# A graph kernel: message scatters eight steps behind the gathers in place of six, and the first loads of the second stage behind its first gathers

## What was changed

`LAG` goes from 6 to 8, so in GpSimd's step k the scatters are those of step k - 8. Eight scatters move from before the last gathers to behind them, and the steps written out ahead of GpSimd's loop become twelve. On SyncE the first steps of the second stage wait for gathers: step 0 for those of edge step 0, steps 2, 3 and 4 for those of edge steps 1, 2 and 3.

```diff
-LAG = 6
+LAG = 8
...
             for n in range(8):
+
+                if n in (0, 2, 3, 4):
+                    sp.wait_ge(got[max(n - 1, 0)], 16 * G)
                 nodes_step(0, n)
...
-            for n in range(8):
+            for n in range(LAG + 4):
                 edges_step(0, n)
-            with pool.Fori(2, SB // 4) as i:
+            with pool.Fori(LAG // 4 + 1, SB // 4) as i:
                 for n in range(4):
                     edges_step(i, n)
```

## What the kernel has to compute

```python
agg = zeros((N, 64)); agg = agg.at[src].add(edge_attr); agg = agg.at[dst].add(edge_attr)
h = relu(concat([x, agg], 1) @ W1 + b1)
x = layernorm(x + h @ W2 + b2)
# second layer: each edge takes the new row of its node dst and adds a message to its node src
q, k, v = per-head products of x with Wq, Wk, Wv
alpha = (q[dst] * k[dst]).sum(-1) / sqrt(16) * (edge_weight * edge_weight_n2)[:, None]
out = segment_sum(alpha[:, :, None] * v[dst], src, N)
x = layernorm(x + out)
```

## The kernel as it stood

| | |
|---|---|
| time, median of 3 | 3111.9 us (3111.34 to 3119.37) |
| profiled execution | 3118.59 us, its span 3116.8 us |
| GpSimd busy | 2347.5 us, 75% of the span |
| TensorE busy | 1563.3 us, 50% |
| VectorE busy | 1973.0 us, 63% |
| first gather of the second stage | 1580.43 us |
| last scatter of the second stage issued | 2905.84 us |
| 1700 to 2900 us: VectorE waits for gathered rows | 305.6 us in 87 waits |
| 1700 to 2900 us: GpSimd waits for landed scatters | 44.1 us in 36 waits |
| 1700 to 2900 us: GpSimd waits for a message | 0.3 us in 1 wait |

### Its profile

The page is one execution under the profiler, slowest core; times in us unless marked ns, Lnnn a source line. Parts: engine busy times, 40 slices in busy tenths (PEclk is TensorE's granted clock), DMA queues, the critical chain, the costliest instruction groups (busy, mean ns, idle before and its releaser), DMA issues. The chain is left out here.

```text
span 3116.8 us, 50681 instructions
## 1 busy us (share of the span) xinstructions
PE 1563.3 (50%) x14858; PEld 1240.2 (40%) x14858; DVE 1973.0 (63%) x5367; ACT 933.9 (30%) x2650; POOL 2347.5 (75%) x1623
## 2 busy tenths in 40 slices
PE   1233333333233323332248888887887788878100
PEld 1233333333222223232235666665655566656100
DVE  2244444444788878886736777767666766667765
ACT  0000000000233333332324444444444444444322
POOL 0478888888888888888867888777777777776644
PEclk6555555555555665555568989888889888888655
DMA  9958888744899999999956666667667766776698
GB/s 388 332 86 192 199 197 188 175 81 66 218 270 271 274 272 278 273 278 294 234 159 187 187 187 187 187 193 200 194 193 206 199 194 194 206 204 174 207 365 323
DMA packets 539657, 678.83 MB, mean 218 GB/s; under 512 B 193758, under 2 KB 409966, under 8 KB 527114
## 3 DMA queue, kind: packets, MB, share of 16 engines
q1 hardware_dynamic: 343740, 550.07, 52.9%
q0 software_dynamic: 187680, 102.54, 23.8%
q10 hardware_dynamic: 8194, 25.75, 2.1%
HBM read 357.34 MB, written 320.85 MB: 218 GB/s over the span
## 5 line engine op out<-in xcount | busy, mean ns | idle before, releaser
L502 POOL DMA_INDIRECT acc<-pay,targets x391 | 627.7, 1605 | 182.9 <-issue 131.9
L538 POOL DMA_INDIRECT edge_rows<-table,gidx x391 | 392.7, 1004 | 126.2 <-issue 114.6
L502 POOL DMA_INDIRECT table<-pay,targets x263 | 410.0, 1559 | 86.3 <-issue 79.6
L502 POOL DMA_INDIRECT table<-held,targetd x263 | 409.5, 1557 | 80.5 <-issue 72.6
L808 PE MATMUL pair<-parts,sames 128*128 128x64 bf16 x5856 | 274.4, 217 | 324.5 <-issue 262.3
L799 PE MATMUL pair<-ident,cols 128*128 128x128 f32 x391 | 108.5, 432 | 585.3 <-ACT cols L599 585.3
L808 PEld LDWEIGHTS pair<-parts,sames 128*128 128x128 bf16 x5856 | 254.7, 114 | 358.9 <-issue 344.4
L862 PE MATMUL pair<-xaT,w 128*128 128x512 f32 x588 | 369.1, 714 | 0.7 <-ACT xaT L660 0.7
L872 PE MATMUL pair<-w2c,hT 128*128 128x64 f32 x2350 | 340.3, 295 | 1.8 <-ACT hT L668 1.8
L872 PEld LDWEIGHTS pair<-w2c,hT 128*128 128x128 f32 x2350 | 334.5, 219 | 3.9 <-ACT hT L668 2.7
L799 PEld LDWEIGHTS pair<-ident,cols 128*128 128x128 f32 x391 | 69.8, 217 | 599.1 <-ACT cols L599 467.6
(11 more groups left out here) (116 smaller groups left out, 3552.1 us busy)
## 6 DMA issues: line engine op xcount, KB each, us to landing
node_rows<-table SPq DMA_DIRECT2D x97, 1280.0 KB
table<-node_rows SPq DMA_DIRECT2D x97, 768.0 KB
table<-held SPq DMA_DIRECT2D x24, 2112.0 KB, 8.2
same_kept<-sames SPq DMA_DIRECT2D x97, 320.0 KB
sames<-same_kept SPq DMA_DIRECT2D x97, 320.0 KB
early_s<-held SPq DMA_DIRECT2D x1, 25344.0 KB, 65.0
early_d<-held SPq DMA_DIRECT2D x4, 6336.0 KB, 27.2
acc<-held SPq DMA_DIRECT2D x22, 1152.0 KB
```

What stands on the lines that cost most here:

```text
L502: nc.gpsimd.indirect_dma_start(dest[:, :], bass.IndirectOffsetOnAxis(ap=target[c][off % 4][:, g:g + 1], axis=0), pay[c][off % 4][:, g * F: ...
L538: nc.gpsimd.indirect_dma_start(xg[off % 4][0:n, g * ROW:(g + 1) * ROW], None, table[:, :], bass.IndirectOffsetOnAxis(ap=gidx[off % 4][0:n, ...
```

## Expected

The prediction took GpSimd's queue to bound the kernel where the change acts. About 5 us lost at the start, delayed loads' gain included, plus 3 at the end made 8 us later: 3118 us, range 3103 to 3132.

## On the chip

The kernel needs nearly the same time, 0.46% more.

The kernel with the change took 3126.83 us (median of 13 runs, 3121.68 to 3136.27), the one before 3115.12 us (13 runs, 3107.97 to 3120.02): ratio 1.0046, 95% interval 1.0037 to 1.0056. The medians are 11.7 us apart; the ratio, which is not the quotient of the two medians (1.0038), would make it 14 us. The profiled executions span 3116.8 us before and 3126.2 us after, so the traces account for 9.4 us, and most of that is already there where the second stage ends: the third stage's first load leaves SyncE at 2917.89 us, against 2909.12 in the earlier trace rows.

A forecast was written before the change was run, and what follows sets the result against it.

The forecast's parts named there:

- The lag frees nothing in the middle: Middle of the second stage: GpSimd's list is unchanged and it waits almost nowhere, so the larger lag gains nothing there.
- GpSimd loses about 5 us at the start: Start of the second stage: first scatter stands behind step 8's indices, at about 1634 to 1636 us, costing about 5 us.
- The delayed loads take 4 us off the first steps: Start of the second stage: delayed node loads let VectorE take gathered rows sooner, some 4 us off the first steps' chain.
- Two bare scatter sets lose 2 to 4 us at the end: End of the second stage: eight scatter sets in place of six follow the last gathers, losing 2 to 4 us.
- The scatters hold the end, not the nodes: End of the second stage: the scatter chain sets the path; node work ends sooner, but little of it lay beyond.
- the strongest way to a faster kernel: End of the second stage: if the node chain holds it, gathers issued some 10 us sooner give about 3102 us.

## Afterwards

### Why the prediction was right, and where its terms were off

The prediction was 3118 us, range 3103 to 3132, with no change beyond 0.3% as likeliest (0.52) and slower as the next (0.31). The time, 3126.83 us against 3115.12 before (ratio 1.0046), lies in the range, which is wide enough for gain and loss alike, and it is the second outcome that came. The terms summed to 8 us later, and 3118 was some 6 us above the 3111.9 us known then; the medians moved by 11.7 us. The direction and the mechanism were right, the size too small.

**The main cause.** The larger lag leaves GpSimd, which bounds the second stage, idle at the stage's start. For two steps more it has only gathers to issue, each set held back until ScalarE has staged the step's indices, and the first scatter moves from 1620.34 to 1639.02 us. Its waits for indices rise from 10.6 to 19.3 us, 8.7 of the 13.2 us by which its idle time before gathers and scatters grows in all. With the lag of 8 alone the kernel took 3132.75 us against 3114.44 (ratio 1.0050); with the delayed loads alone 3112.58 (0.9999). With the change kept and the indices staged one step earlier the way to the first scatter was 8.3 us shorter, and the kernel took 3119.67 us (1.0017) in place of 3126.83.

**"The lag frees nothing in the middle" held.** From 1700 to 2900 us VectorE waits for gathered rows 301.7 us (305.6 before), and between start and end GpSimd's idle time did not fall: it grew by 1 to 3 us, as one counts the end.

**"GpSimd loses about 5 us at the start" had the right mechanism and was too small.** The first scatter was forecast for 1634 to 1636 us and left at 1639.02; the waits grew by 8.7 us. Two estimates inside the term failed. The steps were taken at 8 to 9 us each; from the indices of step 6 (1618.46) to those of step 7 (1627.07) it was 8.6 us, but to those of step 8 (1638.57) 11.5 us more, since ScalarE there stages the indices behind its part in the first node rows. And the gain of the delayed loads was taken as lasting.

**"The delayed loads take 4 us off the first steps" was right for the first step alone.** VectorE took the first rows at 1586.83 in place of 1591.12, 4.3 us sooner; by the indices of step 6 only 1.0 us was left (1618.46 against 1619.41). The trace shows two places where it went. The rows of step 2 came 1.3 us sooner only (1599.47 against 1600.77, after a wait of 3.36 us): the first node load, at 1591.99, now runs beside those gathers. And the step that ends with the indices of step 6 took 10.5 us (1607.93 to 1618.46) in place of 8.9 (1610.49 to 1619.41). It took 10.5 us with the delayed loads alone as well, and 8.6 with the lag alone. In the changed kernel and in the one with the delayed loads alone TensorE has the lower clock through the whole of this step, as the last section shows. That the clock made the step longer would fit, but no run shows it by itself.

**"Two bare scatter sets lose 2 to 4 us at the end" was about right, and rather high.** A bare set is one with no gathers between it and the set before. Behind the last gathers there are eight waits of 24.9 us in place of six of 21.6 us, 3.3 us more. But the two further sets had waits of 1.9 us where they stood before, between gathers, and what the move to the end adds is 1.4 us.

**"The scatters hold the end, not the nodes" held.** The last node rows were done 11 us sooner (2891.29 against 2902.64) and the stage still ended 8.8 us later. Already before the change the landing of the scatters was what the third stage waited for last: SyncE stood 3.4 us longer for it than for the last stored node rows. That the nodes hold the end was the strongest way to a faster kernel, and it did not come.

What stays open: with the indices staged earlier the medians are still 5.2 us apart, while the trace has only 3.1 us more idle time of GpSimd than before the change; the interval (1.0003 to 1.0031) is too wide to say where the rest lies. Nor does a run explain why the middle of the changed kernel has 1 to 3 us more idle time.

### What to carry to other kernels

When one engine issues two kinds of work in a fixed order and bounds the stage, as GpSimd does here, shifting one kind back leaves the steady steps much as they were: price what the engine does while the pipeline fills and drains, and look at each wait there by name. A wait that cost nothing before can come into view when the work that covered it moves away. A gain at a stage's first instruction has to be followed to the bounding engine's first full step, since other waits can absorb it on the way. A larger lag needs its other supplies (here the gather indices) staged further ahead as well; here that gave back 7.2 us and brought no gain over the kernel before.

### What the runs showed of the hardware

TensorE's granted clock at the start of the second stage was at the lower level for longer in the kernel whose first rows came sooner. Columns: the stretch and its length, busy us (instructions) of TensorE (matmuls, then weight loads), VectorE, ScalarE and GpSimd, then the granted clock, the DMA share and GB/s; first the kernel before, then the changed one:

```profile
1610.00:1620.00 10.00, 8.45 (x65) 7.05 (x65) 8.10 (x21) 3.58 (x11) 3.99 (x4) 0.73 0.32 84
1620.00:1630.00 10.00, 8.67 (x83) 6.83 (x84) 9.05 (x24) 5.50 (x13) 8.13 (x6) 1.00 0.74 203
```

```profile
1610.00:1620.00 10.00, 10.00 (x63) 8.02 (x62) 9.05 (x24) 3.75 (x10) 3.61 (x4) 0.50 0.41 125
1620.00:1630.00 10.00, 10.00 (x89) 7.93 (x89) 9.10 (x24) 6.22 (x15) 5.26 (x5) 0.94 0.71 264
```

From 1610 to 1620 us the granted clock is 0.73 before (from 1.2 up to 2.4 GHz within the stretch) and 0.50 after (1.2 GHz throughout), though the trace has TensorE busy for all of the 10 us after. In the three other runs with the delayed loads it is 0.50 to 0.52 there, with the lag alone 0.84. In these traces, one of each kernel, the low clock goes with the delayed loads. It is no single rise in all of them: the changed kernel had 0.77 from 1595 to 1600 us and fell back to 0.50, and with the lag alone the clock, at 1.00 from 1612 to 1616, was at 0.50 again from 1618 to 1622. Four transposes of edge rows took 1.10 us at 1617.96 in the changed kernel, and 0.66 us at 1619.88 before. The traces do not show why the clock stayed low, and no run was spent on it.
